# The quantised context chain moved beside the causal attention, and the ternary weights beside the small feed-forward

## The edit

The ternary weights and the maximum of the context are formed inside the small feed-forward, mostly by VectorE, in a function `beside(s)` called at the end of each step. The two products of the context, the average and the three quantisations are formed inside the causal attention, a chunk of 512 tokens in a step: pass 0 from step 0, pass 1 from step 23 and pass 2 from step 46. ScalarE rounds chunk i in one step (into a buffer of two chunks), GpSimd (before: VectorE) subtracts and clips it, TensorE multiplies it two steps after the rounding, through `FB`, ScalarE moves the product out in that step, and VectorE takes its maximum in the next. `vis` and `image_embeds` overwrite the context in `G1`. Between the passes GpSimd reduces the maximum over the partitions, and VectorE forms the scales three steps later.

```diff
+    FIRST, LAST, CHAIN = -6, 17 if plain else 6, NG + 7
+    def chunk(s, lag):
+        for n in range(3):
+            i = s - lag - CHAIN * n
+            if causal and 0 <= i < NG:
+                return n, i
+        return None, None
+    def scaled(s):
+        return s // CHAIN if causal and s >= 0 and s % CHAIN == NG + 3 and s // CHAIN < 2 else None
...
 TensorE
+            def front_free(s):
+                for lead, moved in ((6, s_ht), (5, s_k), (4, s_q), (3, s_v)):
+                    g = quad(s - 1, lead)
+                    if g is not None:
+                        pe.wait_ge(moved, g + 1)
+            def ctx_product(n, i):
+                rows = CTX if n == 0 else P
+                pe.wait_ge(s_cq, NG * n + i + 1)
+                pe.matmul(FB[:, :], lhsT=sb["t_d2v" if n == 0 else "t_img"][0:rows, 0:P], rhs=qc[0:rows, i % 4, :],
+                          start=True, stop=True).then_inc(s_cp, 1)
...
             def program(s):
-                for lag, do in ((0, score), (1, turn_p)):
-                    t = tile(s, lag)
-                    if t is not None:
-                        do(t)
+                t = tile(s, 0)
+                if t is not None:
+                    score(t)
+                n, i = chunk(s, 2)
+                if n in (0, 1):
+                    front_free(s)
+                    ctx_product(n, i)
+                t = tile(s, 1)
+                if t is not None:
+                    turn_p(t)
...
+                if n in (0, 1):
+                    pe.wait_ge(s_ce, NG * n + i + 1)
                 for lead, do in ((6, turn), (5, keys), (4, queries), (3, values)):
...
 ScalarE
+                n, i = chunk(s, 2)
+                if n in (0, 1):
+                    move_ctx(n, i)
                 t = tile(s, 1)
                 if t is not None:
                     exps(t)
...
+                n, i = chunk(s, 0)
+                if n is not None:
+                    round_ctx(n, i)
...
+            def round_ctx(n, i):
+                rows = CTX if n == 0 else P
+                after(act, s_cs, 3 * n)
+                after(act, s_cq, NG * n + i - 1)
+                if n:
+                    act.wait_ge(s_ce, NG * n)
+                act.activation(rnd[0:rows, i % 2, :], ctx[0:rows, tokens(i)], ACT.Identity, bias=sb["roundc"][0:rows, 0:1],
+                               scale=sb["inv"][0:rows, 0:1]).then_inc(s_cr, 1)
...
 VectorE
+            def ctx_max(n, i):
+                dve.wait_ge(s_ce, NG * n + i + 1)
+                dve.tensor_reduce(out=sb["stat"][:, i:i + 1], in_=ctx[:, tokens(i)], axis=AX.X, op=ALU.max,
+                                  apply_absolute_value=True).then_inc(s_cm, 1)
...
+                n, i = chunk(s, 3)
+                if n in (0, 1):
+                    ctx_max(n, i)
+                elif n == 2:
+                    ctx_average(i)
+                n = scaled(s)
+                if n is not None:
+                    dve.wait_ge(s_cm, (NG + 1) * n + NG)
+                    dve.tensor_reduce(out=sb["amax"][:], in_=sb["stat"][:], axis=AX.X, op=ALU.max).then_inc(s_cm, 1)
+                n = scaled(s - 3)
+                if n is not None:
+                    ctx_scale(n)
...
 GpSimd
+            def quantise_ctx(s):
+                n, i = chunk(s, 0)
+                if n is not None:
+                    rows = CTX if n == 0 else P
+                    out = qimg[:, tokens(i)] if n == 2 else qc[0:rows, i % 4, :]
+                    pool.wait_ge(s_cr, NG * n + i + 1)
+                    if n < 2:
+                        after(pool, s_cp, NG * n + i - 3)
+                    pool.tensor_scalar(out, rnd[0:rows, i % 2, :], ROUND, 127.0, ALU.subtract, ALU.min).then_inc(s_cq, 1)
...
             for g in range(NG):
                 if g:
                     normalise(g)
                 if not plain:
                     add_bias(g)
+                for s in range(4 * g - 10, 4 * g - 6):
+                    quantise_ctx(s)
+            for s in range(4 * NG - 10, NT):
+                quantise_ctx(s)
...
 small feed-forward, VectorE
+            def beside(s):
...
+                if 1 <= s <= len(names):
+                    weight_sum(names[s - 1])
+                if 3 <= s < 3 + NG:
+                    ctx_max(s - 3)
+                if s == 10:
+                    weight_scales()
+                if 11 <= s < 11 + len(names):
+                    ternary(s - 11, names[s - 11])
...
 quantised part
-    weights_to_ternary(nc, sb, sem)
...
-    input_scale(nc, sb, sem, "ctx", "d2v")
-    quantise(nc, sb, sem, "ctx", ctxT, qa, CTX)
-    bit_linear(nc, sb, ps, sem, "vis", "d2v", "bb_d2v", qa, sb["G3"], CTX)
-    input_scale(nc, sb, sem, "vis", "img")
-    quantise(nc, sb, sem, "vis", sb["G3"], qb)
-    bit_linear(nc, sb, ps, sem, "img", "img", "bb_img", qb, sb["G1"])
-    input_scale(nc, sb, sem, "img", "att0")
...
-    quantise(nc, sb, sem, "img", sb["G1"], qa)
     turn_x(nc, sb, ps, sem, "text")
```

More of the change, by code:

```diff
@@ L119, in attention @@
     scale = DIM ** -0.5 if plain else HD ** -0.5
+    s_cr, s_cq, s_cp, s_ce, s_cm = S("c_rounded"), S("c_quantised"), S("c_product"), S("c_moved"), S("c_max")
+    s_call, s_cs, s_av = S("c_allmax"), S("c_scaled"), S("c_averaged")
+    ctx, qimg = sb["G1"], sb["G2"][:].bitcast(BF16)[:, 0:TOK]
+    rnd = sb["G3"][:, 4096:5120].rearrange("p (r n) -> p r n", r=2)
+    qc = sb["G3"][:, 5120:6144].bitcast(BF16).rearrange("p (r n) -> p r n", r=4)
+    tokens = lambda i: slice(512 * i, 512 * i + 512)
     bias_out = None if plain else sb["bo_" + layer]
-    FIRST, LAST = -6, 17 if plain else 6
+    FIRST, LAST, CHAIN = -6, 17 if plain else 6, NG + 7
     full = sb["ident"][:].bitcast(BF16)
@@ L374, in normalise_o, with move_ctx @@
                 ins.then_inc(s_z, 1)
+            def round_ctx(n, i):
[6 more added lines that the diff above has]
+                               scale=sb["inv"][0:rows, 0:1]).then_inc(s_cr, 1)
+            def move_ctx(n, i):
+                w = WS["d2v" if n == 0 else "img"]
+                act.wait_ge(s_cp, NG * n + i + 1)
+                act.activation(ctx[:, tokens(i)], FB[:, :], ACT.Identity, bias=sb["bb_d2v" if n == 0 else "bb_img"][:, 0:1],
+                               scale=sb["osc"][:, w:w + 1]).then_inc(s_ce, 1)
             def set_constants():
@@ L415, in update_x, with ctx_average, ctx_scale @@
                 dve.tensor_tensor(x[:, t, :], ZB, x[:, t, :], ALU.add).then_inc(s_x, 1)
+            def ctx_max(n, i):
+                dve.wait_ge(s_ce, NG * n + i + 1)
+                dve.tensor_reduce(out=sb["stat"][:, i:i + 1], in_=ctx[:, tokens(i)], axis=AX.X, op=ALU.max,
+                                  apply_absolute_value=True).then_inc(s_cm, 1)
+            def ctx_average(i):
+                dve.tensor_reduce(out=sb["avg"][:, 8 * i:8 * i + 8], in_=ctx[:, tokens(i)].rearrange("p (b s) -> p b s", s=SEQ),
+                                  axis=AX.X, op=ALU.add).then_inc(s_av, 1)
+                if i == NG - 1:
+                    dve.wait_ge(s_av, NG)
+                    dve.tensor_scalar(sb["avg"][:], sb["avg"][:], 1.0 / SEQ, None, ALU.mult)
+            def ctx_scale(n):
+                dve.wait_ge(s_call, n + 1)
+                dve.tensor_scalar(sb["isc"][:], sb["amaxall"][:], 1e-8, 1.0 / 127.0, ALU.max, ALU.mult).then_inc(s_cs, 1)
+                dve.wait_ge(s_cs, 3 * n + 1)
+                dve.reciprocal(sb["inv"][:], sb["isc"][:]).then_inc(s_cs, 1)
+                dve.tensor_scalar(sb["osc" if n == 0 else "osc_img"][:], sb["wscale"][:], sb["isc"][:, 0:1], None,
+                                  ALU.mult).then_inc(s_cs, 1)
+                dve.memset(sb["stat"][:], 0.0)
             def stats(t):
@@ L566, in _ @@
                 return
+            def quantise_ctx(s):
[7 more added lines that the diff above has]
+                    pool.tensor_scalar(out, rnd[0:rows, i % 2, :], ROUND, 127.0, ALU.subtract, ALU.min).then_inc(s_cq, 1)
+                n = scaled(s)
+                if n is not None:
+                    pool.wait_ge(s_cm, (NG + 1) * (n + 1))
+                    pool.partition_all_reduce(sb["amaxall"][:], sb["amax"][:], P, bass.bass_isa.ReduceOp.max).then_inc(s_call, 1)
             for g in range(NG):
@@ L617, in normalise_group @@
     ins.then_inc(done, 1)
+WS = {n: i for i, n in enumerate(("d2v", "img", "txt", "att0", "att1", "f1", "f2"))}
+WCOUNT = {"d2v": CTX * P, "img": P * P, "txt": P * P, "att0": P * P, "att1": P * P,
+          "f1": 2 * P * FFN, "f2": P * FFN}
 def shrink_ffn(nc, sb, ps, sem):
@@ L624, in shrink_ffn @@
     s_split, s_ex, s_hid = sem("f_split"), sem("f_expanded"), sem("f_hid_ready")
+    s_zero, s_sum, s_all, s_scale, s_thr, s_lt = (sem(n) for n in ("q_zeroed", "q_summed", "q_all", "q_scaled", "q_thr", "q_lt"))
+    s_cmax, s_call, s_cscale = sem("ctx_max"), sem("ctx_allmax"), sem("ctx_scale")
```

(69 more changed lines are left out.)

## What the kernel has to compute

```python
def bitnet_linear(x, W, b):
    w_scale = jnp.maximum(jnp.mean(jnp.abs(W)), 1e-05)
    qW = jnp.sign(W) * (jnp.abs(W) > 0.5 * w_scale).astype(W.dtype)
    i_scale = jnp.maximum(jnp.max(jnp.abs(x)), 1e-08) / 127.0
    qx = jnp.clip(jnp.round(x / i_scale), -128.0, 127.0)
    out = jnp.einsum('...i,oi->...o', qx, qW) * (w_scale * i_scale)
    return out + b
...
vis = bitnet_linear(dinov2_features, W_d2v, b_d2v)      # the context
image_embeds = bitnet_linear(vis, W_img, b_img)
fused = bitnet_linear(text_embeddings, W_txt, b_txt)    # x after the causal attention
...
avg_img = jnp.mean(image_embeds, axis=1, keepdims=True)
```

## Baseline

| | before |
|---|---|
| median of three runs | 1703.28 us |
| profiled execution, its own time | 1700.38 us |
| span of its profile | 1698.6 us |
| TensorE matmul busy | 1397.3 us (82%) |
| VectorE busy | 1245.6 us (73%) |
| ScalarE busy | 807.5 us (48%) |
| GpSimd busy | 425.6 us (25%) |
| mean granted TensorE clock | 0.906 |

### Its profile

One profiled execution on the slowest core, in us unless ns is written; L12 is line 12 of the kernel. 1 busy time (PEld: TensorE's weight loads), 2 busy tenths in 40 slices (PEclk: granted clock), 3 DMA queues, 4 the chain that ended last, 5 costly groups with the idle time before them and its releaser, 6 DMA issues. The chain is left out here.

```text
span 1698.6 us, 45515 instructions
## 1 busy us (share of the span) xinstructions
PE 1397.3 (82%) x18504; PEld 919.3 (54%) x18544; DVE 1245.6 (73%) x2573; ACT 807.5 (48%) x1212; POOL 425.6 (25%) x493
## 2 busy tenths in 40 slices
PE   4999998599999879969999996224675466899998
PEld 2677776277777623336777775002354134556666
DVE  4788887388888767746777776778799778465655
ACT  1567675255555357724444442464543246333331
POOL 2255554422221097232222310000400000412200
PEclk9999998799999979989999998555798579899999
DMA  5113110001001000000001010000000000234343
GB/s 229 20 19 75 39 22 8 6 17 20 19 19 20 9 0 1 1 2 17 18 16 19 15 19 3 1 0 0 2 3 2 0 1 1 52 79 100 84 108 89
DMA packets 25274, 49.00 MB, mean 29 GB/s; under 512 B 7280, under 2 KB 8304, under 8 KB 24432
## 3 DMA queue, kind: packets, MB, share of 16 engines
q1 hardware_dynamic: 25072, 46.14, 11.1%
HBM read 29.59 MB, written 4.72 MB: 20 GB/s over the span
## 5 line engine op out<-in xcount | busy, mean ns | idle before, releaser
L392 DVE TENSOR_REDUCE sb_ring<-banks 128x16 f32<-128x1024 f32 x192 | 234.6, 1222 | 108.0 <-PE banks L186 55.2
L323 ACT ACTIVATE sb_ring<-banks 128x1024 f32<-128x1024 f32 x192 | 196.5, 1024 | 192.2 <-PE banks L200 192.1
L395 DVE TENSOR_TENSOR sb_ring<-banks,sb_ring 128x1024 f32<-128x1024 f32 x192 | 235.1, 1224 | 6.6
L216 PE MATMUL banks<-sb_ring 128*64 128x18 f32 x6144 | 216.4, 214 | 3.4 <-DVE sb_ring L406 3.3
L216 PEld LDWEIGHTS banks<-sb_ring 128*64 128x64 f32 x6144 | 198.1, 140 | 33.4 <-issue 33.4
L200 PE MATMUL banks<-sb_pack_first,sb_ring 128*128 128x128 f32 x1536 | 208.5, 279 | 0.7 <-DVE sb_ring L395 0.7
L200 PEld LDWEIGHTS banks<-sb_pack_first,sb_ring 128*128 128x128 f32 x1536 | 169.1, 142 | 50.6 <-issue 48.8
L505 POOL TENSOR_SCALAR sb_ring<-sb_x,sb_mean,sb_rstd 128x128 f32<-128x128 f32 x120 | 93.5, 793 | 322.6 <-PE banks L150 322.6
L186 PE MATMUL banks<-sb_G,sb_ring 32*64 32x256 f32 x3072 | 132.6, 401 | 11.9 <-DVE sb_ring L395 11.5
L712 ACT ACTIVATE sb_G<-banks,sb_pack_rest 128x512 f32<-128x512 f32 x128 | 88.6, 780 | 44.2 <-PE banks L667 42.6
L1456 ACT ACTIVATE sb_ring<-banks 128x512 f32<-128x512 f32 x80 | 47.8, 597 | 127.9 <-PE banks L1405 127.9
(11 more groups left out here) (233 smaller groups left out, 2621.9 us busy)
## 6 DMA issues: line engine op xcount, KB each, us to landing
sb_G<-scratch_comb SPq DMA_DIRECT2D x64, 256.0 KB, 6.5
sb_G<-sb_ring SPq DMA_DIRECT2D x720, 16.0 KB
sb_x<-in_x SPq DMA_DIRECT2D x8, 512.0 KB, 7.1
out_x<-sb_x SPq DMA_DIRECT2D x8, 512.0 KB, 8.3
sb_G<-in_ctxT SPq DMA_DIRECT2D x4, 768.0 KB, 5.4
sb_G<-in_pack_early SPq DMA_DIRECT2D x1, 2688.0 KB, 16.0
sb_pack_rest<-in_pack_rest SPq DMA_DIRECT2D x1, 2399.5 KB, 21.1
scratch_comb<-sb_ring SPq DMA_DIRECT2D x8, 64.0 KB
```

The costliest lines, as they stand in the source:

```text
L216: mm = pe.matmul(OB[h, 2 * VW * c:2 * VW * c + 2 * VW], lhsT=pt[:, t % 2, P * c + 64 * b:P * c + 64 * b + 64], rhs=vb[:, g % 2, j, b, c, : ...
L323: act.activation(pt[:, t % 2, :].rearrange("p (g n) -> p g n", g=2), sb["banks"][:, 4:6, :], ACT.Exp).then_inc(s_exp, 1)
L392: dve.tensor_reduce(out=nmx[:, t % 2, :].rearrange("p (g h) -> p g h", g=4), in_=scores, axis=AX.X, op=ALU.max).then_inc(s_max, 1)
L395: dve.tensor_tensor(heads(sx[:, t % 2, :]), scores, nmx[:, t % 2, :].rearrange("p (g h) -> p g h", g=4) .unsqueeze(3).to_broadcast([P, 4, ...
```

## A guess before measuring

The causal attention's loop of TensorE's scores and VectorE's maximum and subtraction was taken to set the cost of the moved work. Sum: 1703.3 - 93.5 + 16 + 4 = 1629.8 us; predicted 1630 us, range 1614 to 1650.

## Timing with the edit

The kernel now needs 3.9% less time.

The kernel after takes 1636.05 us (median of 4 runs, 1634.19 to 1639.20) against 1704.20 us before (median of 4 runs, 1702.84 to 1706.78). The ratio is 0.9605, with a 95% interval of 0.9584 to 0.9626: 68 us faster.

The account below looks back on a forecast made before the run.

Parts of the forecast that it names:

- All of the removed stretch goes, 93.5 us.: Between the last row before the ternary block and the text block's first normalisation: 1055.89 to 1149.38 us disappears, 93.5 us.
- GpSimd has room, so a chunk is quantised in time.: Causal attention: a 128x512 GpSimd pass takes 1.27 us against steps over 4 us, ready for the product two steps later.
- the mechanism, at 3.1 us a pass and about 15 us: Causal attention: quantisation taking 3.1 us would stall the product behind GpSimd's normalisation once a quad, about 15 us more.
- The causal attention pays 13 us for products and maxima, 2 us for the average, 1 us for the scales.: Causal attention: 1.6 us for each of 8 quads, 13 us; averaging's 16 steps, 2 us; two rescalings, 1 us.
- VectorE's maximum overfills the short step: Causal attention: VectorE idles 0.25 or 0.68 us a step and gets another 512-wide maximum of 0.6 us in 32 steps.
- The small feed-forward costs 4 us with the drain.: Small feed-forward: maxima fit VectorE's 1.53 us idle a group; only widest weights' sums and ternary passes overfill, 4 us with drain.
- The feared case: Causal attention: rounding, quantisation, product and copy exceed two steps; TensorE stalls 3.5 us in each of 32 steps, 1740 us.

## Afterwards

### Why the prediction was right, and where it was wrong

The time was 1636.05 us where 1630 us was forecast, inside the range of 1614 to 1650 us, and the direction was right. Its steps:

- "All of the removed stretch goes, 93.5 us." This held, but for 0.4 us of a block that stays, and is the main cause of the outcome. The blocks stood one behind the other with each engine waiting for the next, and the time from the last block of the causal attention to the text's first normalisation fell from 96.3 to 3.2 us, by 93.1 us. With only the ternary weights and the context's maximum moved, and the products and quantisations left behind the attention, the kernel took 1685.68 us against 1700.19 us before in the same series (ratio 0.9910 against 0.9605 for the whole change), so moving the chain brought the larger share.
- "GpSimd has room, so a chunk is quantised in time." This step failed. It took 1.27 us for a 128x512 pass, from an addition; the quantisation, which subtracts and takes a minimum, takes 1.92 us, and once in four steps it begins behind 4.4 us of normalisation and bias. TensorE's product came 1.0 to 1.3 us late for it and the step with the queries took 5.6 us instead of 4.4. With one step more between rounding and product the 63 intervals between score maxima fell from 291.5 to 283.4 us: 8.1 us of lateness that the sum did not have. The prediction had the mechanism, at 3.1 us a pass and about 15 us, but held it for no part of the likely case.
- "The causal attention pays 13 us for products and maxima, 2 us for the average, 1 us for the scales." With the lateness taken away it paid 12.2 us in all (283.4 against 271.2 us). The size was near, the reason half wrong. It was said that VectorE's maximum overfills the short step. With a maximum of 8 columns instead of 512 the loop stayed at 291.4 us, and with both product and maximum narrow it stayed where the narrow product alone had put it (279.3 us). The maximum fits into VectorE's idle time: one step grows and the next shrinks by as much. The average does the same in the full quads and costs 1.3 us in the last steps. What is paid is TensorE's product. By the starts of TensorE's rows, the 32 products take 7.1 us of its row (0.22 us each), and 3.8 us go with their waiting for ScalarE, which has to copy the values or the transposes out of the same bank first (0.38 and 0.11 us in two of a quad's four steps). Making the product 64 columns wide instead of 512 took off 4.1 us and left those waits.
- "The small feed-forward costs 4 us with the drain." It grew by 1.2 us, because the wide ternary passes too fell mostly into idle time. Another 2.2 us appeared at the head of the causal attention, which the sum did not have; TensorE's first 16 products there took 6.34 us instead of 5.07, and a second run of products 9.3 us instead of 8.4, both at a lower granted clock. With only the weights' part moved this head was 2.0 us longer too.
- Nothing was said of GpSimd's reductions over partitions. The one in front of the text's scale stood 5.82 us behind the maximum that it waits for, where it had stood 0.26 us behind it. In the kernel before, the chain's own reductions stood in front of the text's, with no other GpSimd work between them. With a spare reduction at the end of GpSimd's program in the attention, 5.55 us were gone from the text's stage.

So the terms that were missed (8.1 us of lateness, 5.6 us at the reduction, 2.2 us at the head) are about 16 us, and those that were too large (4 us in the attention, 3 us in the feed-forward) give back 7. What is left of the gap to the measured time is of the size by which runs of one kernel differ (1634.19 to 1639.20 us). The feared case, 3.5 us of stall in each of 32 steps, did not come: the product was 1.0 to 1.3 us late in one step of four.

### What to carry to other kernels

A serial chain of small blocks that doesn't depend on the large stage in front of it is worth most of its length when it is cut into one chunk a step: 93 us came off, 20 us were paid in the attention and about 9 us in other stretches, and the span of the profiled execution became 65 us shorter. Give the slowest borrowed engine its lead by its own worst step, not by its mean: count what stands in its program in front of the chunk (4.4 us here) and the chunk's own pass, and put the consumer behind that sum. And look for spare time in the order of the engine that is in turn: VectorE's maxima were free here, while a product in TensorE's row was not, nor its wait for a bank that another engine had yet to empty.

### What the runs showed of the hardware

- A reduction over partitions behind other GpSimd operations was preceded by about 6 us in which nothing is shown: GpSimd idled 5.76 us between a bias addition and the reduction in the small feed-forward of the kernel after, and 6.06 us in front of the spare reduction. Where the value was ready only later, nothing of it was seen: another reduction of the small feed-forward, with 38.76 us of idle time in front of it, stood 0.29 us behind its maximum. Where a block begins with the reduction, idle time in the block before did not help: the text's followed 53.26 us of idle time and stood 5.82 us behind its maximum. The Trainium skill, "GPSIMD Engine Reference", section "Instruction dispatch", says that the first call to a freshly loaded kernel pays a load of about 6 us with no visible instruction; these traces agree with the size and with nothing being shown, and no row shows what fills the time. The way back costs as well: in the small feed-forward the normalisation that follows the reduction begins 6.85 us after it, as GpSimd's timeline of the kernel after has it:

```profile
646.64 1.27 POOL L959 TENSOR_TENSOR sb_x<-sb_x,sb_pack_rest 128x512 f32<-128x512 f32 x1
653.67 0.49 POOL L966 PARTITION_ALL_REDUCE sb_wall<-sb_wsum  x1 [5.76 <-issue]
661.01 3.16 POOL L952 TENSOR_SCALAR sb_ring<-sb_x,sb_mean,sb_rstd 128x128 f32<-128x128 f32 x4 [6.85 <-issue]
```

- A 128x512 pass with two operations and constants (subtract, then minimum, fp32 to bf16) takes GpSimd 1.92 us, also with 96 partitions, while VectorE did 128x1024 of it in 0.69 us in the kernel before. The Trainium skill, "GPSIMD Engine Reference", section "Engine selection", calls one-input operations on GpSimd roughly line-rate; at 3.75 ns a column against VectorE's 0.67 ns this pass is not, and the measurement decides.
- At the head of a stage 2.2 us more went with a lower granted clock, more than the 1.2 us by which the work moved into the stage before it made that stage longer. The clock had a mean of 0.71 over the first 14.4 us of the causal attention instead of 0.78 over 13.0 us, after TensorE had been idle 5.89 instead of 5.26 us.
- The idle time that a TensorE row shows can be less than what its wait costs: the product shown with 0.22 us of idle time started 0.83 us behind the scores, where the row behind the scores starts 0.45 us after them with nothing to wait for.
